# Order of the work between attention and experts: last attention result, router products, row statistics, and the DMA of biases and rows

## The edit

- TensorE turns the last attention result right after the third group of router tokens; the four router products of the first half follow the output projection, and in the second half the four turnings come before the four products. Warming matmuls go: 8 between turning and rows, and 3 of 8 before the first expert.
- The 16 statistics over the first 192 values stand 3 before the last gate, 4 before the last addition and 9 after it (before: 8, 8, 0). Clearing the padded router weights comes before the last two normalisations, and the copy into them is ScalarE's.
- Four conversions and the padding rows of VectorE move from before the logits to later places; ScalarE copies the logits before it takes the root. The gate biases use bank 7 as well.
- The up bias is broadcast in four DMAs during attention's sixth and seventh steps (before: two, after the last values were placed), into `z_stack` instead of `v_t`; the normalised rows go to `v_t` instead of `z_stack`. The first half of the rows goes to `out` in the fifth step. The down bias is sent ahead of the second half of the rows.

```diff
--- before.py
+++ after.py
@@ -38,7 +38,7 @@
 ASSIGN = TILES * TOP_K
 PIECES = 4
 PIECE = ASSIGN // PIECES
-GATE_BANK = (0, 1, 2, 5, 6, 0, 1, 2)
+GATE_BANK = (0, 1, 2, 5, 6, 7, 0, 1)
 ROW = L_COL + EXPERTS
 
 EPS_COL = 1e-6
@@ -161,9 +161,9 @@
         z_stack_v = z_stack[:].rearrange("p (a l) (h n) -> p a l h n", a=2, h=2)
 
 
-        xn = z_stack[:].rearrange("p l n -> p (l n)").bitcast(fp32).rearrange("p (n l) -> p n l", n=N_HALF)
+        xn = v_flat[:, 0:8 * TOK].rearrange("p (n l) -> p n l", n=N_HALF)
         gate_b_all = x_rows[:].rearrange("p n l -> p (n l)")
-        up_b_all = v_flat[:, 0:EXPERTS * FF]
+        up_b_all = z_stack[:].rearrange("p l n -> p (l n)").bitcast(fp32)
         down_b_all = et_flat
         x_t = [[half[:, TOK * k:TOK * k + TOK] for k in range(4)] for half in (qe_words, se_flat)]
         ws_flat = w_stage[:].rearrange("p k w -> p (k w)")
@@ -283,6 +283,19 @@
             sp.dma_start(rw_sb, router_w.rearrange("(c p) e -> p c e", p=P)).then_inc(s["r_in"], 16)
             sp.dma_start(rb_row, router_b.partition_broadcast(P)).then_inc(s["r_in"], 16)
 
+            up_rows = up_b.rearrange("e i -> (e i)")
+            o_view = out[0:TOKENS, :].rearrange("(d h n) l -> h d n l", h=2, n=N_HALF)
+
+            def spread_up_biases(k):
+
+                part = slice(EXPERTS * FF // 4 * k, EXPERTS * FF // 4 * (k + 1))
+                sp.dma_start(up_b_all[:, part], up_rows[part].partition_broadcast(P)).then_inc(s["up_rows"], 16)
+
+            def rows_to_out(part, h):
+
+                cols = slice(L_HALF * part, L_HALF * (part + 1))
+                sp.dma_start(o_view[h, :, :, cols], x_rows[64 * h:64 * h + 64, :, cols]).then_inc(s["x1_out"], 16)
+
             def load_weights(e):
 
                 parts = (gate_w[e].rearrange("(c p) i -> p c i", p=P), up_w[e].rearrange("(c p) i -> p c i", p=P),
@@ -295,6 +308,13 @@
                     c = 2 if k < 2 else 4
                     sp.dma_start(w_stage[:, k, :].rearrange("p (c i) -> p c i", c=c),
                                  parts[k]).then_inc(s[f"w_in{k}"], 16)
+                    if e == EXPERTS - 3 and k >= 1:
+                        sp.wait_ge(s["x1_ready"], 1 + PAIRS // 2)
+                        rows_to_out(0, k - 1)
+                    if e == EXPERTS - 2 or (e == EXPERTS - 1 and k == 0):
+                        for i in range(2):
+                            sp.wait_ge(s[f"z_in{i}"], 16 * (PAIRS // 2 - 1))
+                        spread_up_biases(k if e == EXPERTS - 2 else 3)
 
             def copy_tokens(j):
 
@@ -331,21 +351,11 @@
 
             sp.wait_ge(s["v_in"], 16 * GROUP * PAIRS)
             sp.dma_start(gate_rows, gate_b).then_inc(s["rows_in"], 16)
-            o_view = out[0:TOKENS, :].rearrange("(d h n) l -> h d n l", h=2, n=N_HALF)
-            up_rows = up_b.rearrange("e i -> (e i)")
-            for part in range(2):
-                if part == 1:
-                    sp.wait_ge(s["av_ps"], 2 * PAIRS)
-                    for k in range(2):
-                        half = slice(EXPERTS * FF // 2 * k, EXPERTS * FF // 2 * (k + 1))
-                        sp.dma_start(up_b_all[:, half], up_rows[half].partition_broadcast(P)).then_inc(s["up_rows"], 16)
-                sp.wait_ge(s["x1_ready"], 1 + PAIRS // 2 * (part + 1))
-                cols = slice(L_HALF * part, L_HALF * (part + 1))
-                for h in range(2):
-                    sp.dma_start(o_view[h, :, :, cols], x_rows[64 * h:64 * h + 64, :, cols])\
-                        .then_inc(s["x1_out"], 16)
-
+            sp.wait_ge(s["av_ps"], 2 * PAIRS)
             sp.dma_start(down_b_all, down_b.rearrange("e l -> (e l)").partition_broadcast(P)).then_inc(s["bias_rows"], 16)
+            sp.wait_ge(s["x1_ready"], 1 + PAIRS)
+            for h in range(2):
+                rows_to_out(1, h)
 
             for part in range(2):
                 if part == 0:
@@ -783,27 +793,17 @@
             router_tokens(0, 1)
             attend(PAIRS - 1, 1, 1)
             router_tokens(0, 2)
+            turn_result(PAIRS - 1)
+            router_tokens(0, 3)
+            project_out(PAIRS - 1)
             pe.wait_ge(s["rw_ready"], 2)
-            router_logits(0, 0)
-            router_tokens(0, 3)
-            router_logits(0, 1)
-            turn_result(PAIRS - 1)
-            router_logits(0, 2)
-            router_logits(0, 3)
-            keep_warm(4, bank[5])
-            project_out(PAIRS - 1)
-            keep_warm(4, bank[5])
-
-
+            for k in range(4):
+                router_logits(0, k)
             pe.wait_ge(s["x1_ready"], 1 + PAIRS)
-            router_tokens(1, 0)
-            router_tokens(1, 1)
-            router_logits(1, 0)
-            router_tokens(1, 2)
-            router_logits(1, 1)
-            router_tokens(1, 3)
-            router_logits(1, 2)
-            router_logits(1, 3)
+            for k in range(4):
+                router_tokens(1, k)
+            for k in range(4):
+                router_logits(1, k)
 
             pe.wait_ge(s["lt_ready"], 1)
             for k in range(4):
@@ -813,8 +813,8 @@
             def gate_bias_rows(experts):
 
                 for e in experts:
-                    if e >= 5:
-                        pe.wait_ge(s["gb_ready"], e - 4)
+                    if e >= 6:
+                        pe.wait_ge(s["gb_ready"], e - 5)
                     pe.matmul(bank[GATE_BANK[e]], ident[0:EXPERTS, e:e + 1].broadcast_to([EXPERTS, P]), gate_rows,
                               start=True, stop=True).then_inc(s["gb_ps"], 1)
 
@@ -834,7 +834,7 @@
                                stop=(a == ASSIGN - 1))
             mm.then_inc(s["tab_ps"], 1)
             gate_bias_rows(range(6, EXPERTS))
-            keep_warm(4)
+            keep_warm(3, bank[3])
 
 
             GU = [[bank[0], bank[1]], [bank[2], bank[3]]]
@@ -912,7 +912,7 @@
             for b in range(3):
                 load_expert(b, b)
             tokens_in(0, 0, first=True)
-            keep_warm(4)
+            keep_warm(2, bank[3])
             pe.wait_ge(s["gb_ready"], EXPERTS)
             e0 = weights_of(0)
             hidden(0, 0, 0, e0, first=True)
@@ -1086,6 +1086,8 @@
                 act.wait_ge(s["rt_ps"], 4 * c + k + 1)
                 act.activation(x_t[c][k], bank[k][:], ACT.Copy).then_inc(s["rt_sb"], 1)
 
+            act.wait_ge(s["rw_ready"], 1)
+            act.activation(rw_pad[:, :, 0:EXPERTS], rw_sb, ACT.Copy).then_inc(s["rw_ready"], 1)
             tokens_out(0, 0)
             tokens_out(0, 1)
             tokens_out(0, 2)
@@ -1102,10 +1104,10 @@
             tokens_out(1, 1)
             tokens_out(1, 2)
             tokens_out(1, 3)
+            act.wait_ge(s["logit_ps"], 1)
+            act.activation(logit_t, bank[4][:], ACT.Copy).then_inc(s["lt_ready"], 1)
             act.wait_ge(s["mean_ready"], 2 * TILES)
             act.activation(sd_col, mv[:, :, 1], ACT.Sqrt, bias=eps_tok).then_inc(s["root_out"], 1)
-            act.wait_ge(s["logit_ps"], 1)
-            act.activation(logit_t, bank[4][:], ACT.Copy).then_inc(s["lt_ready"], 1)
             act.wait_ge(s["rs_ready"], 1)
             for n in range(TILES - 4):
                 normalised(n)
@@ -1400,21 +1402,23 @@
             dve.sem_inc(s["x1_ready"], 1)
             for j in range(PAIRS):
                 dve_step(j)
+            dve.memset(rw_pad, 0.0).then_inc(s["rw_ready"], 1)
             normalise(PAIRS - 1, 0)
             normalise(PAIRS - 1, 1)
 
-            dve.memset(rw_pad, 0.0).then_inc(s["rw_ready"], 1)
-            dve.wait_ge(s["rw_ready"], 1)
-            dve.tensor_copy(rw_pad[:, :, 0:EXPERTS], rw_sb).then_inc(s["rw_ready"], 1)
-
             head, tail = slice(0, L_COL - 2 * PAIR), slice(L_COL - 2 * PAIR, L_COL)
-            dve.wait_ge(s["x1_ready"], 1 + PAIRS - 2)
-            for n in range(TILES // 2):
-                dve.bn_stats(bn2[:, n, 0:6], x_rows[:, n, head]).then_inc(s["stats_ready"], 1)
+
+            def head_stats(tiles):
+
+                dve.wait_ge(s["x1_ready"], 1 + PAIRS - 2)
+                for n in tiles:
+                    dve.bn_stats(bn2[:, n, 0:6], x_rows[:, n, head]).then_inc(s["stats_ready"], 1)
+
+            head_stats(range(3))
             apply_gate(PAIRS - 1)
-            for n in range(TILES // 2, TILES):
-                dve.bn_stats(bn2[:, n, 0:6], x_rows[:, n, head]).then_inc(s["stats_ready"], 1)
+            head_stats(range(3, 7))
             add_rows(PAIRS - 1)
+            head_stats(range(7, TILES))
 
 
             dve.wait_ge(s["x1_ready"], 1 + PAIRS)
@@ -1424,20 +1428,12 @@
             for n in range(TILES):
                 dve.bn_aggr(mv[:, n, :], bn2[:, n, :]).then_inc(s["mean_ready"], 1)
             dve.wait_ge(s["mean_ready"], 2 * TILES)
-            dve.wait_ge(s["route_p"], N_TABLES)
-            step(dve.tensor_copy(iota_f, r_iota128))
-            step(dve.tensor_copy(thr_f, r_thr))
-            step(dve.tensor_copy(tid_h, r_tid))
```

(18 more changed lines are left out.)

## What the kernel has to compute

```python
# _ln: layer norm with gain and bias; _ln_c and _ln_t: without them
def conv(msa, pairs, ...):                      # attention over n = 32, for each of the 256 columns l
    x = _ln(transpose(msa, (0, 3, 2, 1)), ln_m_g, ln_m_b)
    bias = einsum('bijc,ch->bijh', _ln(pairs, ln_p_g, ln_p_b), Wb)
    q, k, v = heads(x @ Wq), heads(x @ Wk), heads(x @ Wv)
    g = sigmoid(heads(x @ Wg + bg))
    w = softmax(einsum('blhnd,blhmd->blhnm', q, k) / sqrt_c + bias)
    attn = g * einsum('blhnm,blhmd->blhnd', w, v)
    return transpose(attn @ Wo + bo, (0, 3, 2, 1))

def ffn(hidden_states, ...):                    # 8 experts, 2 for each token
    x = hidden_states.reshape(-1, 256)
    probs = softmax(x @ router_w + router_b)
    top_v, top_i = top_k(probs, 2)              # top_v then divided by its sum
    gate = einsum('td,edi->eti', x, gate_w) + gate_b[:, None, :]
    up = einsum('td,edi->eti', x, up_w) + up_b[:, None, :]
    expert_out = einsum('eti,eid->etd', silu(gate) * up, down_w) + down_b[:, None, :]
    return einsum('te,etd->td', weights, expert_out)

x = x + conv(_ln_c(x), ...)
t = _to_tokens(x)
t = t + ffn(_ln_t(t), ...)
```

## The kernel as it stood

| what | before |
|---|---|
| median of 3 runs | 355.02 us (353.1 to 356.85) |
| profiled execution, its own time | 352.96 us |
| its span in the trace | 351.1 us |
| mean granted TensorE clock | 0.938 |
| PE, DVE, ACT, POOL busy | 291.0, 275.5, 194.9, 208.8 us |
| share of the chain that ended last | PE 48%, DVE 21%, issue 13%, DMA 5%, ACT 5% |
| one turning of an attention result (4 transposes) | 0.66 us |
| one output projection (8 matmuls) at full clock | 1.08 us |
| one row statistic over 192 values, over 64 values | 0.27, 0.13 us |
| router: turning of 4 tiles, product of one quarter of the tokens | 0.66, 0.52 us |

### Profiler output for the unedited kernel

The page is one execution under the profiler, slowest core; times in us unless marked ns, Lnnn a source line. Parts: engine busy times, 40 slices in busy tenths (PEclk is TensorE's granted clock), DMA queues, the critical chain, the costliest instruction groups (busy, mean ns, idle before and its releaser), DMA issues.

```text
span 351.1 us, 11105 instructions
## 1 busy us (share of the span) xinstructions
PE 291.0 (83%) x3773; PEld 177.6 (51%) x3774; DVE 275.5 (78%) x569; ACT 194.9 (55%) x356; POOL 208.8 (59%) x171
## 2 busy tenths in 40 slices
PE   0597848767977766967989999999999999999970
PEld 0196435444554444323436666666666666666640
DVE  3989796878899998878658788888877888888740
ACT  0277776866879745477235555555555555545530
POOL 2633122887688988762430776666667586676462
PEclk9998996998999999995589999999999999999996
DMA  7450111464665658979224878677677678877652
GB/s 185 87 184 0 63 35 37 155 212 127 206 223 189 203 171 227 295 223 234 56 56 93 121 123 129 127 129 134 122 143 124 120 125 135 142 130 124 100 77 30
DMA packets 72000, 47.36 MB, mean 135 GB/s; under 512 B 48504, under 2 KB 63864, under 8 KB 71584
## 3 DMA queue, kind: packets, MB, share of 16 engines
q1 hardware_dynamic: 63616, 36.19, 40.6%
q0 software_dynamic: 7584, 10.65, 19.0%
q10 hardware_dynamic: 768, 0.14, 0.3%
HBM read 23.43 MB, written 9.63 MB: 94 GB/s over the span
## 4 chain that ended last, share of the span: by engine, by line
PE 48%; DVE 21%; issue 13%; DMA 5%; ACT 5%; POOLq 3%; POOL 3%; ACTq 0%; DVEq 0%
PE bank L871 21%; PE bank L894 10%; DMA out_dram<-z_two,gate 4%; DVE maxes L1331 4%; DVE s_exp L1340 3%; DVE e_t L1350 2%; POOLq L538 2%; PE bank L597 2%; PE bank L859 2%; PE bank L771 2%; PE bank L688 2%; POOL w_stage L531 2%; PE bank L561 2%; ACT kq L1044 2%; ACT s_exp L1050 2%
## 5 line engine op out<-in xcount | busy, mean ns | idle before, releaser
L871 PE MATMUL bank<-w_exp,v_t 128*128 x468 | 114.4, 381 | 1.4 <-DVE v_t L1530 1.4
L543 POOL DMA_INDIRECT out_dram<-z_two,gate x39 | 67.3, 1726 | 50.5 <-ACT z_two L1165 34.2
L871 PEld LDWEIGHTS bank<-w_exp,v_t 128*128 128x128 f16 x468 | 46.1, 98 | 41.5 <-issue 3.7
L894 PE MATMUL bank<-w_exp,kq 128*128 x468 | 57.7, 273 | 0.9 <-DVE w_stage L1576 0.8
L531 POOL DMA_INDIRECT w_stage<-token_rows,gate x39 | 41.0, 1050 | 23.5 <-issue 9.1
L894 PEld LDWEIGHTS bank<-w_exp,kq 128*128 128x128 f16 x468 | 45.6, 98 | 14.8 <-issue 1.4
L446 POOL TENSOR_TENSOR w_exp<-w_stage,w_exp 128x1024 f16<-128x1024 f32 x16 | 34.1, 2133 | 19.3 <-ACT w_exp L1055 19.3
L1156 ACT ACTIVATE kq<-w_stage 128x512 f16<-128x512 f32 x38 | 23.9, 630 | 37.8 <-DVE w_stage L1559 37.8
L1566 DVE TENSOR_TENSOR kq<-w_stage,kq 128x512 f16<-128x512 f32 x38 | 26.3, 692 | 16.7 <-ACT kq L1156 16.7
L1551 DVE TENSOR_TENSOR kq<-bank,v_t 128x512 f32<-128x512 f32 x39 | 27.0, 691 | 8.1 <-PE bank L871 7.9
L1559 DVE TENSOR_TENSOR w_stage<-s_exp,kq 128x512 f32<-128x512 f32 x39 | 27.3, 701 | 4.3 <-DVE kq L1551 1.2
(11 more groups left out here) (252 smaller groups left out, 506.5 us busy)
## 6 DMA issues: line engine op xcount, KB each, us to landing
w_stage<-in_L_ffn_gate_w_dram SPq DMA_DIRECT2D x8, 512.0 KB, 3.8
w_stage<-in_L_ffn_up_w_dram SPq DMA_DIRECT2D x8, 512.0 KB, 3.5
w_stage<-in_L_ffn_down_w_dram SPq DMA_DIRECT2D x8, 512.0 KB
v_t<-v_row SPq DMA_DIRECT2D x32, 72.0 KB, 2.1
x_rows<-in_x_dram SPq DMA_DIRECT2D x8, 256.0 KB, 5.9
out_dram<-x_rows SPq DMA_DIRECT2D x4, 512.0 KB, 6.0
v_t<-in_L_ffn_up_b_dram SPq DMA_DIRECT2D x2, 1024.0 KB, 10.4
token_rows<-z_stack SPq DMA_DIRECT2D x4, 512.0 KB, 6.4
```

Source lines behind the costliest of these rows:

```text
L543: pool.indirect_dma_start(out, bass.IndirectOffsetOnAxis(t_scatter[:, b:b + 1], 0), yw[b % 2], None, compute_op=ALU.add).then_inc(s[f"y_la ...
L871: mm = pe.matmul(GU[par][k][:], xs[par][:, c, :], w_exp[:, w * W_EXP + k * W_PIECE + c * FF:][:, bass.ds(e, FF)], start=(n == 0), stop=(n ...
L894: mm = pe.matmul(YB[:, 0:L_COL], hs[par][:, c, :], w_exp[:, w * W_EXP + 2 * W_PIECE + c * L_COL:][:, bass.ds(e, L_COL)], start=(n == 0), s ...
```

## Forecast, written ahead of the run

VectorE was taken to set attention, then one chain from last attention result through addition, row statistics and routing to gather. Savings of 4.3 (logits) and 0.7 (warming matmuls) sum to 5.0 us; 350.2 us was predicted, range 347.3 to 353.2.

## On the chip

The kernel now needs 1.4% less time.

| what | before | after |
|---|---|---|
| median | 354.39 us (353.1 to 356.85, 4 runs) | 349.54 us (347.03 to 350.7, 4 runs) |
| ratio to before | | 0.986, 95% interval 0.981 to 0.991 |
| profiled execution, its own time | 352.96 us | 347.03 us |
| its span | 351.1 us | 345.2 us |
| mean granted TensorE clock | 0.938 | 0.926 |

A forecast was written before the change was run, and what follows sets the result against it.

The forecast's parts named there:

- The rows are final 4.8 us earlier: Between attention and routing: turning first and ScalarE's copy put the rows final at about 140.7 us instead of 145.5.
- GpSimd's tables (the index constants that the routing uses) then set the end, and the logits begin 4.3 us sooner: Before routing: tables done near 148.7 us, VectorE ready near 148.3; logits begin near 149.0 instead of 153.3.
- The early DMAs cost nothing: In attention, DMA 0.57 busy: bias broadcasts and half the output, 3 MB or about 10 us, move there; nothing charged.
- Everything to the gather shifts along: From logits to gather: all work comes earlier with the logits, so their 4.3 us saving is kept.
- Three warming matmuls fewer are worth 0.7 us: Behind the gather: three matmuls of 0.43 us go, part given back as real work runs longer at low clock; 0.7 saved.
- The strongest way to the other side: In attention: 1.5 MB of broadcasts in one step stall three steps 2 to 3 us each, 358 us; slower given 0.06.

## Looking back

### Why the prediction was right, and which sizes were off

The prediction was 350.2 us (347.3 to 353.2), faster; 349.54 was measured. (The forecast saving of 5.0 us off 355.02 gives 350.0; 350.2 was put down.)

The main cause of the gain is TensorE's new order: it turns and projects the last attention result at once, ahead of the router products and without warming matmuls between. In the kernel before that result was normalised at 136.99 us and turned only behind router products:

```profile
136.57 0.42 DVE L1362 TENSOR_TENSOR att_n<-bank,tok_s 128x256 f32<-128x256 f32 x1
...
141.09 0.66 PE L714 MATMUL bank<-ident,att_n 128*128 128x128 f32 x4
```

With the turn first, the rows are final (the last addition has ended) 3.44 us after the last normalisation instead of 8.52, and the routing of the logits starts 3.71 us sooner. With TensorE's old order put back alone, 3.40 of those 3.71 us were gone; about 2.7 of them are TensorE's own by an estimate from that trace, and 0.7 come from ScalarE's root, which then waited behind its copy of the late logits. (That one run took 355.87 us, but 3.15 us of it were lost in attention.) The parts of the new order were not tried one by one.

- *The rows are final 4.8 us earlier.* Measured 5.08. The step rested in part on taking the 1.39 us of VectorE's copy of the router weights for a wait for GpSimd. With the copy put back on VectorE it took 2.12 us and ended 0.02 us behind GpSimd's subtraction. The Trainium skill, page "SBUF — State Buffer", section "Who interferes with whom", says that of a VectorE operation in a two-port mode, which a copy can be in, and a GpSimd instruction the one that starts first keeps the other waiting for the whole instruction. This row agrees, though the trace does not show the copy's mode. The copy alone was worth little, though: with it back on VectorE the logits came 0.19 us later.
- *GpSimd's tables (the index constants that the routing uses) then set the end, and the logits begin 4.3 us sooner.* The tables did set it, by more than forecast: VectorE waited 1.71 us for them, where 0.4 was expected. The saving was 3.71.
- *The early DMAs cost nothing.* This is the term that was wrong: broadcasts of the up bias and half of the output, moved under attention, were charged nothing. I had looked at the slack of the value placements; the load of the last up weights had none. Queued behind a broadcast it held ScalarE 1.59 us and GpSimd 0.5 us, and GpSimd was the engine that the saving now hung on (in the kernel before the same DMAs did not hold GpSimd). With the DMAs at their old place alone the logits came 11.98 us after the last normalisation instead of 12.58 (4.31 us sooner than before, the 4.3 of the prediction), and the kernel took 348.1 us, too near 349.54 for the medians to tell apart. So the DMA half of the change is worth nothing: alone on the kernel before it gave 354.45 us beside 353.5, a ratio of 1.000 (0.996 to 1.004).
- *Everything to the gather shifts along.* Not wholly: 0.47 us were lost between the logits and the first table matmul. Three two-input operations of VectorE took 0.53 us instead of 0.29 while GpSimd normalised rows, where the kernel before has one at 0.52; the two more are 0.48 us. That GpSimd is what lengthens them is read from the traces only and was not tried.
- *Three warming matmuls fewer are worth 0.7 us.* Measured 1.16 us from the first table matmul to the first down product; with the three put back, 0.98 of them returned. I had taken too much off for the low clock. The moment at which the clock rises is part of this figure and varies: with GpSimd's tables made sooner it rose 3.6 us later after the first table matmul, and the first eighteen expert matmuls took 1.34 us longer.

In sum 3.71 minus 0.47 plus 1.16 is 4.40 us, where 5.0 was forecast; the medians differ by 4.85. Two terms came out too large by 0.6 and 0.47 us and one too small by 0.46, so that part of the agreement is luck. The strongest way to the other side, attention stalled by three broadcasts in one step, did not come about: that step's DMA share rose from 0.57 to 0.87, and it still took 10.25 us.

### What to carry to other kernels

When a change pulls work forward, ask which engine is next to end the wait and whether anything else in the change makes that engine later: here a DMA moved for relief held back, through a weight load, the tables that had just become the end. An in-order engine's queue is worth reading for what stands ahead of the one result that others wait for; here the order on TensorE alone carried most of what the change gained. And a saving early in a serial stage may stop at the next transfer or be lost to the clock: with GpSimd's tables made sooner the logits gained 1.18 us, the gather nothing, and the first down product came 0.86 us later.

### What the runs showed of the hardware

The granted clock did not follow the path. TensorE's last matmul before routing ended at 155.95 us before the change, and the clock fell at 157.2; in the changed kernel 146.97 and 147.6. With GpSimd's tables made ahead of its zero rows it fell at 146.8, while TensorE was still at the gate biases' matmuls, which ended at 148.03. It then stood at the low level for 20.5 us before, 23.9 after, and 27.3 with the tables first, and came back 11.9, 10.4 and 14.0 us after the first table matmul, though from the microsecond after that one's start on TensorE was busy for 0.74 us or more of each. From the windows of 1 us of the changed kernel, and then of the one with the tables first:

```profile
171.00:172.00 1.00, 1.00 (x5) 0.48 (x4) 0.00 (x0) 0.00 (x0) 0.44 (x1) 0.77 0.00 0
```

```profile
174.00:175.00 1.00, 1.00 (x6) 0.49 (x5) 0.42 (x1) 0.55 (x1) 0.90 (x1) 0.92 0.00 0
```

With levels of 0.50 and 1.00 the mean of such a window gives the moment: 0.77 is a rise at 171.46, and 0.92 one at 174.16. The second comes 2.7 us later by the clock on the wall and 3.6 us later after the first table matmul (160.15 with the tables first, 161.04 in the changed kernel). What sets the moment was not found; in the first eighteen expert matmuls it cost 1.34 us of a change that had saved 1.18. In attention, too, some stretches at the low level come in some executions only (85.5 to 89.0 us in the trace of before, 75.4 to 78.8 with the copy back on VectorE), and with the others' differing length they move the end of the last normalisation between 134.9 and 138.6 us from one trace to the next, as much as the change is worth.
